# Self-attention of a decoder in groups of four strips, with undivided probabilities, and the score scales of two softmaxes moved to the keys

## The chip, the cores and the metric

The kernel runs on all 8 cores of one Trainium2 chip. Every core runs the same program on its own slice and no core waits for another. The metric is the device time of the slowest core in microseconds (us), as the median of several executions. A profile shows one execution; the times, durations and waits below come from such a profile, and times of instructions are counted from the start of the span of that core.

## What is computed

Two decoder layers, each of self-attention, cross-attention and a feed-forward part with experts, each followed by `x = layernorm(x + part(x))`. The change sits in the first part, the self-attention of layer 0 (the code calls it a0), with B=4 batches, T=256 positions, D=128 features, H=16 heads of 8:

```python
Q = (x @ Wq.T + bq).reshape(Bb, Tt, H, hd).transpose(0, 2, 1, 3)      # K, V alike
scores = jnp.einsum('bhqd,bhkd->bhqk', Q, K) / jnp.sqrt(jnp.float32(hd))
scores = scores + jax.nn.sigmoid(et_gate) * tp + is_gate              # tp: a bias by distance
attn = jax.nn.softmax(scores, axis=-1)
context = jnp.matmul(attn, V)                                         # then reshaped and @ Wo.T + bo
x = _layernorm(x + attention)
```

The second softmax that is touched is that of layer 1's cross-attention (x1), `softmax(q @ k / sqrt(d))` over 319 keys. Only where its factor 1/sqrt(8) is multiplied in changes there.

## The kernel before

All instructions are written out by hand for five engines: PE (TensorE), DVE (VectorE), ACT (ScalarE), POOL (GpSimd) and SP, which only issues DMAs. A list of steps, ORDER, is walked once by each engine; an engine issues what it has to do for a step, in that order, and semaphores tie the engines together. So the list fixes the order on each engine's queue. ORDER is `a0_project`, the first masks, `a0_bias`, the rounds of `attention`, then the string MIDDLE (end of a0, cross-attention x0, feed-forward f0, start of layer 1's d1), then the rounds of d1, x1 and f1. PSUM has 8 banks; `Banks.take` hands a bank to a step of PE and makes it wait until the bank's last user was read.

In a0 each core works on 4 of the 16 heads for all 4 batches, which makes 16 strips s of 256 queries by 256 keys. The queries of batch b lie on partitions 32b to 32b+31, 8 for each of the 4 heads. For a strip the kernel does this:

- `mask` (L1090 on POOL, L1216 on DVE for the first three): a copy of the queries in which all but one head of one batch is zero, QB[:, s].
- `scores` (L577, PE): two products of 128 rows by 256 columns (each fp32 product is two instructions) into one bank.
- `exps` (L1222, DVE): adds the bias, negated, and takes the least over each row; (L932, ACT): exp with that least as its bias, with the sum over the row accumulated as a second output.
- `finish` (L1232, DVE): reciprocal of the sums, and both halves of the strip multiplied by it.
- `turn` (L589, PE): four 128x128 transposes; (L939, ACT): their bank copied to PT.
- `values` (L599, PE), once for four strips: 32 products of 64 columns; (L944, ACT): the result copied to a0_heads.

`a0_out` (L615) multiplies by Wo, then `add`, `var` and `normed` make the layernorm of one of the two tiles q of 128 rows. After that x0 runs per tile: `x0_turn`, `x0_query`, `x0_scores`, and on DVE `x0_biased` (L1358), `x0_less` (L1368). `x0_context` (L627, L1341, L1085) makes the keys and values of x0 from the context; it needs only the weights.

SP loads six packs of weights in order; `LATE` (L77) holds back the fourth until 4 strips have their exps, the fifth until 8, the sixth until 16. The first three are issued together at the start. EARLY (L335) is the number of products of a constant that PE does while it waits for the first pack; `stay_busy` (L545) and `d1_fill` put such products elsewhere.

Of the kernel before, what the change touches and what calls it, by code (L numbers as in the profile page):

```python
# [31 lines left out]
P = 128  # L32
# [22 lines left out]
FIRST_MASKS = 3  # L55
# [21 lines left out]
LATE = {"fourth": 4, "fifth": 8, "sixth": H}  # L77


def attention(kind, items, mask_ahead):  # L80


    rounds = []
    for i in range(-1, items + 3):
        r = []
        if 0 <= i + mask_ahead < items and i + mask_ahead >= FIRST_MASKS:
            r.append(("mask", kind, i + mask_ahead))
        if i + 1 < items:
            r.append(("scores", kind, i + 1))
        if 0 <= i < items:  # L90
            r.append(("exps", kind, i))
        if 0 <= i - 1 < items:
            r.append(("finish", kind, i - 1))
        if 0 <= i - 2 < items:
            r.append(("turn", kind, i - 2))
        if i >= 3 and (i - 3) % G4 == G4 - 1:
            r.append(("values", kind, (i - 3) // G4))
        if r:
            rounds.append(r)
    return rounds  # L100
# [88 lines left out]
scores a0 9, exps a0 8, scores a0 10, turn a0 6, finish a0 7, mask a0 12, exps a0 9, finish a0 8, turn a0 7,  # L189
mask a0 13, scores a0 11, finish a0 9, turn a0 8, exps a0 10, scores a0 12, values a0 1, mask a0 14, exps a0 11,  # L190
turn a0 9, finish a0 10, exps a0 12, mask a0 15, a0_out 0, scores a0 13, finish a0 11, add a0 0, turn a0 10,
scores a0 14, var a0 0, exps a0 13, finish a0 12, turn a0 11, scores a0 15, finish a0 13, exps a0 14, exps a0 15,
turn a0 12, normed a0 0, values a0 2, x0_turn 0, turn a0 13, finish a0 14, finish a0 15, x0_turned 0, turn a0 14,
turn a0 15, values a0 3, x0_query 0, a0_out 1, x0_queried 0, add a0 1, x0_scores 0 0, var a0 1, x0_biased 0 0,
normed a0 1, x0_scores 0 1, x0_turn 1, x0_less 0 0, x0_turned 1, x0_biased 0 1, x0_query 1, x0_exp 0 0, x0_queried 1,
# [20 lines left out]

def first_masks(kind):
    return [("mask", kind, s) for s in range(FIRST_MASKS)]


def order():
    yield ("a0_project",)
# [1400 lines left out]
```

## Time and profile before

| what | value |
|---|---|
| median of 3 runs | 192.08 us (191.98 to 192.29) |
| the profiled execution's own time | 192.35 us |
| its span on the slowest core (7) | 189.7 us; the cores: 187.6 to 189.7 |
| busy, share of the span | PE 89%, PE weight loads 67%, DVE 61%, ACT 44%, POOL 25% |
| a0 stage on core 7 | first strip's `exps` on DVE 11.32, second tile's `add` 49.56 |
| chain that ended last | PE 55%, DVE 12%, issue 11%, POOL 8%, ACT 7%, DMA 5% |

The page gives the busy time of each engine, the span in 40 slices, the chain of work that ended last, the costliest groups of instructions, and the DMAs. The 61% of DVE and the 44% of ACT are means over stages: in a0 both are far higher, which the table of stretches shows. Busy time of PE counts products that are there only to keep it busy.

### The profile page before, as it was taken

The page shows a single profiled execution, that of the slowest core. Times are in us where ns is not written, and L with a number is a line of the kernel's source. Part 1 is how long each engine was busy: PE and PEld are TensorE (multiplying, and loading weights), DVE is VectorE, ACT ScalarE, POOL GpSimd, SP SyncE. Part 2 cuts the span into 40 slices and gives each one's busy share as a digit, 9 for nine tenths or more (in the row PEclk, how much of TensorE's full clock was granted, in tenths as well). Part 3 has the DMA queues.
Part 4 walks back from the last instruction along what each step waited for, and adds up shares of the span by engine and source line. Part 5 has one row for each costly group of instructions (what it writes and reads, how often), then busy time and mean ns, then how long its engine had stood idle before and what let it go on. Part 6 is the DMA issues. An engine that isn't in the chain of part 4 may idle for free.

```text
span 189.7 us, 4407 instructions; the slowest of 8 cores (187.6 to 189.7 us)
## 1 busy us (share of the span) xinstructions
PE 169.2 (89%) x1656; PEld 126.4 (67%) x1656; DVE 116.3 (61%) x371; ACT 84.2 (44%) x205; POOL 46.6 (25%) x68
## 2 busy tenths in 40 slices
PE   7869997987979989899799999999988999779991
PEld 7758876866658989799655533442577466468991
DVE  0188999880578357756268975941235688642853
ACT  2146678874043872231400646467501575632320
POOL 8268195100110101249394000000004000014001
PEclk9999999997999999999999999999999999999998
DMA  5800857008950000000000000000000000000000
GB/s 139 260 17 0 253 198 232 0 3 268 312 183 0 5 0 0 0 3 3 0 5 0 0 0 3 2 0 3 2 0 0 3 0 3 0 3 0 2 0 14
DMA packets 1284, 9.11 MB, mean 48 GB/s; under 512 B 240, under 2 KB 496, under 8 KB 752
## 3 DMA queue, kind: packets, MB, share of 16 engines
q1 hardware_dynamic: 1264, 8.84, 14.7%
q8 instruction: 13, 0.21, 0.5%
q14 instruction: 7, 0.06, 0.1%
HBM read 8.77 MB, written 0.07 MB: 47 GB/s over the span
## 4 chain that ended last, share of the span: by engine, by line
PE 55%; DVE 12%; issue 11%; POOL 8%; ACT 7%; DMA 5%; SPq 0%; POOLq 0%; DVEq 0%; ACTq 0%
PE PS L543 44%; DMA of_third<-in_third 5%; PE PS L595 4%; POOL QB L1105 2%; DVE least L1241 2%; PE PS L845 2%; POOL QB L1110 2%; DVE QB L1363 1%; DVE acc L1414 1%; PE PS L757 1%; PE PS L556 1%; PE PS L779 1%; ACT PT L921 1%; DVE x_mx L1366 1%; ACT PR L935 1%
## 5 line engine op out<-in xcount | busy, mean ns | idle before, releaser
L543 PE MATMUL PS<-of_second 128*128 128x128 f32 x202 | 27.4, 283 | 2.2 <-DVEq L1283 1.1
L543 PEld LDWEIGHTS PS<-of_second 128*128 128x128 f32 x202 | 24.7, 195 | 6.1 <-issue 2.5
L1262 DVE TENSOR_REDUCE d_top<-PS 128x2 f32<-128x512 f32 x32 | 20.1, 686 | 5.4 <-PE PS L543 4.8
L1116 POOL TENSOR_TENSOR rstd<-mv,neghalf 128x1 f32<-128x1 f32 x9 | 5.0, 555 | 73.9 <-DVE mv L1305 73.9
L935 ACT ACTIVATE PR<-PR,least 128x256 f32<-128x256 f32 x32 | 16.0, 501 | 8.8 <-DVE least L1227 8.5
L543 PE MATMUL PS<-QB,d_k 32*128 32x512 f32 x64 | 19.4, 631 | 0.3 <-DVE d_top L1262 0.3
L543 PE MATMUL PS<-QB,d_qs 32*128 32x512 f32 x64 | 19.3, 630 | 0.0
L543 PE MATMUL PS<-k_all,QB 128*128 128x256 f32 x64 | 16.4, 387 | 2.2 <-POOL QB L1096 1.4
L983 ACT ACTIVATE PR<-PS 128x512 f32<-128x512 f32 x16 | 9.1, 597 | 14.8 <-PE PS L543 14.5
L543 PEld LDWEIGHTS PS<-k_all,QB 128*128 128x128 f32 x64 | 11.1, 190 | 4.3 <-POOL QB L1096 1.8
L1236 DVE TENSOR_SCALAR PR<-PR,recip 128x256 f32<-128x256 f32 x32 | 13.4, 459 | 0.6
L921 ACT COPY PT<-PS 128x512 f32<-128x512 f32 (+1 forms) x20 | 11.1, 553 | 2.6 <-PE PS L845 1.5
L1227 DVE CUSTOM_DVE_ANT_0 PR<-PS,bias_neg 128x256 f32<-128x256 f32 x32 | 12.0, 417 | 0.1
L1096 POOL TENSOR_SCALAR QB<-q_neg,of_first 128x256 f32<-128x256 f32 x13 | 12.0, 936 | 0.0
L595 PE MATMUL PS<-of_second,PR 128*128 128x128 f32 x64 | 9.8, 276 | 2.3 <-issue 1.2
L1120 POOL TENSOR_TENSOR rstd<-mv,neghalf 128x2 f32<-128x2 f32 x2 | 1.4, 714 | 42.3 <-DVE mv L1320 42.3
L983 ACT ACTIVATE PT<-PS 128x512 f32<-128x512 f32 x16 | 8.6, 614 | 4.8 <-PE PS L543 4.8
L595 PEld LDWEIGHTS PS<-of_second,PR 128*128 128x128 f32 x64 | 7.3, 140 | 5.1 <-issue 4.3
L543 PEld LDWEIGHTS PS<-QB,d_qs 32*128 32x128 f32 x64 | 6.5, 183 | 5.8 <-issue 4.9
L1105 POOL TENSOR_SCALAR QB<-d_k,d_only 128x128 f32<-128x128 f32 x14 | 8.2, 608 | 5.4 <-DVEq L1438 5.4
L543 PEld LDWEIGHTS PS<-QB,d_k 32*128 32x128 f32 x64 | 6.7, 183 | 3.9 <-DVE QB L1269 2.1
L543 PE MATMUL PS<-fT,of_sixth 128*128 128x128 f32 x72 | 9.1, 276 | 0.0
(211 smaller groups left out, 321.2 us busy)
## 6 DMA issues: line engine op xcount, KB each, us to landing
of_sixth<-in_sixth SPq DMA_DIRECT2D x1, 3456.0 KB, 13.7
of_fourth<-in_fourth SPq DMA_DIRECT2D x1, 2056.0 KB, 10.9
of_fifth<-in_fifth SPq DMA_DIRECT2D x1, 1057.0 KB, 6.2
of_third<-in_third SPq DMA_DIRECT2D x1, 1025.0 KB, 9.5
of_first<-in_first SPq DMA_DIRECT2D x1, 586.0 KB, 6.7
of_second<-in_second SPq DMA_DIRECT2D x1, 320.0 KB, 7.5
d_w<-in_fifth SPq DMA_DIRECT2D x16, 4.0 KB
out<-X SPq DMA_DIRECT2D x1, 64.0 KB, 1.6
```

The lines of the kernel that those rows point to most:

```text
L543: return pe.matmul(o, l, r, start=start, stop=stop, skip_group_check=True)
L595: last = pe.transpose(PS[:, i, kt * T + qt * P:kt * T + (qt + 1) * P], probs(s, qt)[:, kt * P:(kt + 1) * P], ident)
L845: last = pe.transpose(PS[:, i, kb * P:(kb + 1) * P], PR[:, s % RING, kb * P:(kb + 1) * P], ident)
L921: act.copy(dst, src(i)).then_inc(banks.free[i], 1)
L935: last = act.activation(probs(s, qt), probs(s, qt), ACT.Exp, scale=-1.0, bias=least[:, s, qt, 0:1], accum_out=sums[:, s, qt, 0:1])
L983: act.activation(d1_probs(g, kt, i), PS[:, k, :], ACT.Exp).then_inc(banks.free[k], 1)
L1096: pool.tensor_scalar(QB[:, s, :], q_neg[:, 0, :], mask[:, m:m + 1], None, ALU.mult).then_inc(masked_p, 1)
L1105: last = pool.tensor_scalar(d1_km[:, g, j, q * P:(q + 1) * P], d1_k[:, g, q * P:(q + 1) * P], d1_only[:, j:j + 1], None, ALU.mult)
L1116: pool.tensor_tensor(rstd[:, q:q + 1], mv[:, q, 1:2], neghalf[:, :], ALU.pow).then_inc(rstd_new, 1)
L1227: last = dve.tensor_tensor_reduce(out=probs(s, qt), in0=PS[:, i, qt * T:(qt + 1) * T], in1=bias_neg[:, qt, :], scale=1.0, scalar=HIGHEST, ...
L1236: last = dve.tensor_scalar(probs(s, qt), probs(s, qt), recip[:, s, qt, 0:1], None, ALU.mult)
L1262: dve.tensor_reduce(d1_top[:, g % 2, qt, :, at:at + 1].rearrange("p j w -> p (j w)"), PS[:, k, :].rearrange("p (j t) -> p j t", j=2), AX.X ...
```

## The change

- The queries of the four batches already lie on different 32-row strips. A copy QB[:, g] now keeps head g of all four batches, so 4 copies are made instead of 16 (one on DVE, three on POOL, `masked_p`). `a0_four` does the scores of four strips at once, each as products over 32 rows of its own, into four banks.
- The probabilities are no longer divided: `finish` is gone, and so is the accumulated sum of ACT's exp. `a0_output` runs the products of `values` twice, first with ones in place of the values, which gives the sums in the same layout, then with the values. `a0_taken` (DVE) takes the reciprocal of the sums, 64 columns, and multiplies.
- The copies from PSUM after the transposes are split: even strips on DVE, odd ones on ACT.
- The order is now cycles of four strips (`a0_cycle`), and MIDDLE is written anew up to the cross-attention's second tile: the first x0 tile's steps and `x0_context` lie among the last outputs of a0.
- DVE's bias chain moves ahead of the queries; 1/sqrt(8) moves from the queries to the keys, in a0 and x1; `d1_only` is made at the start.
- SP: the third pack waits for the second's arrival, the fourth for 4 strips, the fifth and sixth for the second tile of a0's layernorm. EARLY falls from 16 to 10; 4 such products precede `a0_values` and 3 stand at strip 4's transposes.

```diff
+def a0_cycle(g):
+    h = G4 * (g + 1)
+    steps = [("a0_block", h - 4), ("a0_block", h - 3), ("a0_copy", h - 4), ("a0_copy", h - 3), ("a0_four", g + 1)]
+    if g > 0:
+        steps.append(("a0_output", g - 1))
+    steps += [("a0_block", h - 2), ("a0_block", h - 1)]
+    steps += [(name, h + n) for n in range(G4 - 1) for name in ("a0_least", "a0_exp")]
+    steps += [("a0_least", h + G4 - 1), ("a0_copy", h - 2), ("a0_copy", h - 1)]
+    if g > 0:
+        steps.append(("a0_taken", g - 1))
+    return steps + [("a0_exp", h + G4 - 1)]
...
+a0_block 12, a0_block 13, a0_copy 12, a0_copy 13, a0_out 0, add a0 0, var a0 0, x0_context, a0_output 2, a0_block 14,
+normed a0 0, a0_copy 14, x0_turn 0, x0_turned 0, a0_block 15, a0_taken 2, x0_query 0, a0_copy 15, x0_queried 0, x0_scores 0 0,
+x0_biased 0 0, x0_less 0 0, x0_exp 0 0, a0_output 3, a0_taken 3, x0_scores 0 1, a0_out 1, x0_biased 0 1, add a0 1,
+x0_probs 0 0, x0_placed 0 0, var a0 1, x0_less 0 1, normed a0 1, x0_exp 0 1, x0_turn 1, x0_turned 1, x0_query 1,
+x0_queried 1, x0_scores 1 0, x0_biased 1 0, x0_scores 1 1, x0_less 1 0, x0_probs 0 1, x0_biased 1 1,
...
     yield ("a0_bias",)
+    yield ("a0_four", 0)
+    yield ("a0_values",)
+    for s in range(G4):
+        yield ("a0_least", s)
+        yield ("a0_exp", s)
+    yield ("a0_valued",)
+    for g in range(G4 - 1):
+        yield from a0_cycle(g)
...
+A0_SCORES, A0_TURNS, A0_REST, X0_KV = (0, 1, 2, 7), (3, 4, 6), (6,), (0,)
...
-EARLY = 16
+EARLY = 10
+LATER = 4
...
-                if p in LATE:
-                    sp.wait_ge(exp_new, LATE[p])
+                if p == "third":
+                    sp.wait_ge(arrived["second"], N_IN)
+                if p == LATE[0]:
+                    sp.wait_ge(exp_new, G4)
+                elif p in LATE:
+                    sp.wait_ge(x_new, X_NEW[("a0", 1)])
...
+            def a0_four(g):
...
+                for tt in range(QT):
+                    for b in range(B):
+                        if tt == 0:
+                            places.append(banks.take(pe, ("a0_s", G4 * g + b), A0_SCORES))
+                        rows = slice(STRIP * b, STRIP * (b + 1))
+                        last = mm(PS[:, places[b], tt * T:(tt + 1) * T], QB[rows, g, tt * P:(tt + 1) * P],
+                                  k_all[rows, 0, :])
...
+            def a0_output(g):
+                for j in range(G4):
+                    banks.await_read(pe, ("a0_t", G4 * g + j))
...
+                for o, vals in ((n, None), (0, a0_vals)):
+                    for r in range(RS):
+                        places = slice(PADV - HD * r, PADV - HD * r + STRIP)
+                        for kt in reversed(range(QT)):
+                            for j in range(G4):
+                                s = G4 * g + j
+                                last = mm(PS[STRIP * j:STRIP * (j + 1), i, o:o + n],
+                                          a0_ones[:, places] if vals is None else vals[:, kt, s, places],
+                                          PT[:, s % RING, kt * T + r * n:kt * T + (r + 1) * n],
+                                          r == 0 and kt == QT - 1, r == RS - 1 and kt == 0)
...
-                    last = act.activation(probs(s, qt), probs(s, qt), ACT.Exp, scale=-1.0,
-                                          bias=least[:, s, qt, 0:1], accum_out=sums[:, s, qt, 0:1])
+                    last = act.activation(probs(s, qt), probs(s, qt), ACT.Exp, scale=-1.0, bias=least[:, s, qt, 0:1])
...
+            pool.wait_ge(masked, 1)
+            for g in range(1, G4):
+                pool.tensor_scalar(QB[:, g, :], q_neg[:, 0, :], d1_only[:, g:g + 1], None, ALU.mult).then_inc(masked_p, 1)
...
-            def finish(kind, s):
-                dve.wait_ge(exp_new, s + 1)
-                link(dve.reciprocal(recip[:, s, :, 0], sums[:, s, :, 0]))
-                for qt in range(QT):
-                    last = dve.tensor_scalar(probs(s, qt), probs(s, qt), recip[:, s, qt, 0:1], None, ALU.mult)
-                last.then_inc(probs_new, 1)
+            def a0_taken(g):
+                n = US * AS
+                i = banks.await_full(dve, ("a0_y", g))
+                link(dve.reciprocal(a0_r[:, g % 2, :], PS[:, i, n:2 * n]))
+                dve.tensor_tensor(a0_heads[:, g // 2, :, g % 2, :], PS[:, i, 0:n].rearrange("p (u a) -> p u a", a=AS),
+                                  a0_r[:, g % 2, :].rearrange("p (u a) -> p u a", a=AS), ALU.mult).then_inc(banks.free[i], 1)
...
+def a0_copied_by_vector(s):
+    return s % 2 == 0
```

## Rows read from the trace of the kernel before

**Rows 1.** The cores: span and mean granted TensorE clock.
```profile
core 0: 187.8 us, clock 0.998
...
core 3: 188.8 us, clock 0.991
...
core 7: 189.7 us, clock 0.987
```

**Rows 2.** Stretches, core 7: start:end, length, then PE, PEld, DVE, ACT, POOL busy, clock.
```profile
28.00:32.00 4.00, 2.81 (x19) 2.12 (x18) 3.88 (x14) 3.33 (x11) 3.27 (x4) 1.00 0.73 230
...
44.00:48.00 4.00, 2.96 (x70) 2.77 (x70) 0.00 (x0) 0.94 (x3) 0.00 (x0) 0.60 1.02 339
```

**Rows 3.** Timeline, core 7, strips in a0: start, length, engine, line, operation.
```profile
27.23 0.41 DVE L1227 CUSTOM_DVE_ANT_0 PR<-PS,bias_neg 128x256 f32<-128x256 f32 x1
...
29.06 0.41 DVE L1227 CUSTOM_DVE_ANT_0 PR<-PS,bias_neg 128x256 f32<-128x256 f32 x1
...
29.23 0.63 PE L595 MATMUL PS<-of_second,PR 128*128 128x128 f32 x4 [0.86 <-issue]
...
29.70 1.03 PE L543 MATMUL PS<-k_all,QB 128*128 128x256 f32 x4
...
29.93 1.03 DVE L1236 TENSOR_SCALAR PR<-PR,recip 128x256 f32<-128x256 f32 x2
...
32.49 1.10 PE L543 MATMUL PS<-PT,a_vals 128*32 128x64 f32 x64
```

**Rows 4.** Groups of instructions by form, DVE and ACT: count, busy, mean ns.
```profile
L1254 DVE COPY PT<-PS 128x384 f32<-128x384 f32 x12 | 6.1, 549 | 1.5 <-PE PS L845 1.4
...
L1378 DVE RECIPROCAL x_rs<-PS 128x16 f32<-128x16 f32 x2 | 0.5, 252 | 0.4 <-PE PS L543 0.4
...
L1471 DVE RECIPROCAL x_rs<-PS 128x4 f32<-128x4 f32 x1 | 0.2, 183 | 1.0 <-PE PS L871 1.0
...
L921 ACT COPY PT<-PS 128x512 f32<-128x512 f32 x16 | 9.1, 571 | 1.0 <-PE PS L595 0.8
...
L1039 ACT ACTIVATE sg<-PS 128x256 f32<-128x256 f32 x9 | 3.5, 384 | 7.8 <-PE PS L543 7.8
```

**Rows 5.** Timeline, core 7, later stages: products over 32 rows, four at a time.
```profile
96.06 1.14 PE L543 MATMUL PS<-QB,d_qs 32*128 32x512 f32 x8
...
152.35 0.82 PE L543 MATMUL PS<-QB 32*128 32x319 f32 x8
```

**Rows 6.** Timeline, core 7, end of a0 and start of x0.
```profile
40.03 0.42 DVE L1227 CUSTOM_DVE_ANT_0 PR<-PS,bias_neg 128x256 f32<-128x256 f32 x1
...
45.09 1.94 PE L543 MATMUL PS<-PT,a_vals 128*32 128x64 f32 x64 [1.04 <-ACT PT L921]
...
56.71 0.69 DVE L1363 TENSOR_TENSOR QB<-PS,x_fb 128x512 f32<-128x512 f32 x1 [0.69 <-PE PS L543]
...
64.50 0.37 DVE L1427 TENSOR_TENSOR lam<-of_fifth 128x8 f32<-128x8 f32 x2
```

**Rows 7.** Timeline, core 7, the start, then the same fill on core 3.
```profile
1.05 6.79 PE L543 MATMUL PS<-plain 128*128 128x128 f32 x32 [1.05 <-DVE plain L1178]
...
7.50 0.20 ACT L928 ACTIVATE gates_<-of_first 128x1 f32<-128x1 f32 x1 [5.49 <-DMA of_first<-in_first]
...
7.77 1.07 PE L543 MATMUL PS<-of_first 128*32 128x256 f32 x16
...
11.32 0.42 DVE L1227 CUSTOM_DVE_ANT_0 PR<-PS,bias_neg 128x256 f32<-128x256 f32 x1
...
1.05 5.90 PE L543 MATMUL PS<-plain 128*128 128x128 f32 x32 [1.05 <-DVE plain L1178]
```

**Rows 8.** DMA issues, core 7: KB of each, median us from issue to landing.
```profile
of_sixth<-in_sixth SPq DMA_DIRECT2D x1, 3456.0 KB, 13.7
...
of_fifth<-in_fifth SPq DMA_DIRECT2D x1, 1057.0 KB, 6.2
of_third<-in_third SPq DMA_DIRECT2D x1, 1025.0 KB, 9.5
```

More of the change, by code:

```diff
@@ L72 @@
 PACK_COLS = {p: sum(w for _, w in parts) for p, parts in PACKS.items()}
[L77 to L100, printed above, removed]
+LATE = ("fourth", "fifth", "sixth")
+def a0_cycle(g):
[9 more added lines that the diff above has]
+    return steps + [("a0_exp", h + G4 - 1)]
 TOP_ROW = 2 * HD
@@ L188 @@
 MIDDLE = """
[L189 to L195, printed above, removed]
-x0_less 0 1, x0_probs 0 0, x0_scores 1 0, x0_biased 1 0, x0_placed 0 0, x0_exp 0 1, x0_scores 1 1, x0_less 1 0,
-x0_probs 0 1, x0_biased 1 1, x0_values 0 0, x0_placed 0 1, x0_exp 1 0, x0_values 0 1, x0_heads 0, x0_less 1 1,
+a0_block 12, a0_block 13, a0_copy 12, a0_copy 13, a0_out 0, add a0 0, var a0 0, x0_context, a0_output 2, a0_block 14,
[3 more added lines that the diff above has]
+x0_queried 1, x0_scores 1 0, x0_biased 1 0, x0_scores 1 1, x0_less 1 0, x0_probs 0 1, x0_biased 1 1,
+x0_values 0 0, x0_placed 0 1, x0_exp 1 0, x0_values 0 1, x0_heads 0, x0_less 1 1,
 x0_back 0, x0_backed 0, x0_out 0, x0_probs 1 0, x0_exp 1 1, add x0 0, var x0 0, normed x0 0, x0_placed 1 0,
@@ L214, in middle @@
         yield (name, *(int(a) if a.isdigit() else a for a in args))
-def first_masks(kind):
-    return [("mask", kind, s) for s in range(FIRST_MASKS)]
 def order():
     yield ("a0_project",)
-    yield from first_masks("a0")
     yield ("a0_bias",)
-    rounds = [step for r in attention("a0", H, FIRST_MASKS) for step in r]
-    rounds.insert(rounds.index(("turn", "a0", 1)) + 1, ("a0_values",))
-    rounds.insert(rounds.index(("turn", "a0", 3)) + 1, ("x0_context",))
-    yield from rounds[:rounds.index(("scores", "a0", 9))]
+    yield ("a0_four", 0)
[6 more added lines that the diff above has]
+        yield from a0_cycle(g)
     yield from middle()
@@ L569, in a0_values @@
             def a0_values():
-                i = banks.take(pe, "a0_v", REST)
+                i = banks.take(pe, "a0_v", A0_REST)
+                for _ in range(LATER):
+                    mm(PS[:, i, 0:P], plain[:, :], plain[:, :])
                 for kt in range(QT):
@@ L902, in f1_down @@
                 last.then_inc(banks.full[i], 1)
-            part = {"a0_project": a0_project, "a0_values": a0_values, "scores": scores, "turn": turn, "values": values,
+            part = {"a0_project": a0_project, "a0_values": a0_values, "a0_four": a0_four, "a0_block": a0_block, "a0_output": a0_output,
                     "a0_out": a0_out, "x0_context": x0_context, "x0_turn": x0_turn, "x0_query": x0_query,
@@ L1039, in f1_silu @@
                 act.activation(sg[:, e % F1_AHEAD, :], PS[:, i, 0:HH * P], ACT.Silu).then_inc(sg_new, 1)
-            part = {"a0_project": a0_project, "exps": exps, "table": table, "turn": turn, "values": values, "x0_exp": x0_exp,
+            part = {"a0_project": a0_project, "a0_exp": a0_exp, "a0_copy": a0_copy, "table": table, "x0_exp": x0_exp,
                     "x0_placed": x0_placed, "f0_tanh": f0_tanh, "f0_hidden": f0_hidden, "d1_projected": d1_projected,
```

124 lines of the change are left out of this document (50 added, 74 removed).

## The prediction

> **What bounds the kernel now.** I read the cores first [rows 1]: all eight lie within 2.1 us, so a gain has to reach every core, and the one with the worst luck sets the time. Core 7, the slowest, has a mean clock of 0.987 where core 0 has 0.998. Then the table of stretches [rows 2]. In self-attention (a0) from 28 to 32 us DVE is busy 3.88 of 4.00 us, ACT 3.33, PE 2.81: the stage hangs on DVE, with ACT close behind, and the page's mean of 61% for DVE hides that. The timeline says what DVE does [rows 3]: from the start of one strip's `exps` to the next are 1.83 us (27.23 to 29.06), and in each of these the two multiplications of `finish` take 1.03 us. So the division of the probabilities costs more than half of the period of the engine that bounds the stage. PE's share of a strip is a score of 1.03 us and transposes of 0.63 us, and for four strips 1.10 us of `values` [rows 3]. Third, the end of the stage [rows 2, 6]: from 44 to 48 us the granted clock falls to 0.60 on the mean, and the last `values` takes 1.94 us where the one at 32.49 took 1.10.
>
> I measure the stage from the first strip's `exps` on DVE, 11.32 [rows 7], to `x0_biased 1 0`, the first big DVE step of x0's second tile, 56.71 [rows 6]. From there on the order of the steps is the same in both kernels. The stretch is 45.4 us: 28.7 until the last strip's `exps` (40.03, rows 6), and a tail of 16.7.
>
> **The new work of four strips, engine by engine.** PE: `a0_four` has 16 instructions of 256 columns over 32 rows, as many columns as the 8 of 512 in d1, which took 1.14 us [rows 5]. Bounds: 0.82, the other row there, and 4.1, four times today's 1.03, if the row groups did not run side by side. I take 1.14, the same count of columns. Four transposes of strips in a row I take at 0.5 each, a little under the 0.63 of one that stands alone [rows 3], so 2.0. `a0_output` is twice the 64 instructions of `values`: 2.2 [rows 3]. Sum 5.3 us.
>
> DVE: four times `a0_least`, unchanged, 0.70 of issue each (two instructions of 0.41 that overlap a little, rows 3): 2.8. Two copies of 512 columns: 384 columns take 0.55 [rows 4], so 0.65 each, between 0.55 and 0.73 (in proportion): 1.3. `a0_taken`: the reciprocal takes 0.183 for 4 columns and 0.252 for 16 [rows 4], 5.8 ns a column, so 0.53 for 64 (at least 0.25), and 0.3 for the product and the wait between: 0.8. Sum 4.9.
>
> ACT: an exp of 256 columns without the accumulated sum as Silu's 0.384 [rows 4], 0.77 a strip: 3.1. Two copies at 0.57 [rows 4]: 1.1. Sum 4.2.
>
> So the period of four strips goes from 4 x 1.83 = 7.3 us to about 5.4, and the bound from DVE to PE, with DVE 0.4 behind. What was removed is far larger than the gain: `finish` had up to 16 x 1.03 = 16.5 us of DVE, and the scores had 16 x 1.03 us of PE where the fours take 4.6, but the sums by products put 1.1 us per four strips back on PE.
>
> **Walking the order.** I laid the steps on the engines' queues with these durations; 0 is the start of the first `a0_four`. First `a0_least` 1.2, strips 0 to 3 done with exps at 5.1; second `a0_four` 5.0 (after values and two transposes); third 10.2, because the transposes of strip 5 need the bank that DVE's copy of strip 2 frees at 9.7, behind four `a0_least`; fourth 15.6; last strip's `a0_least` 18.9. Then PE runs without much waiting: transposes 12 and 13 at 20.0, `a0_out 0` 21.0, `x0_context` 22.1, output 2 to 24.9, transposes 14, x0's turn, transposes 15 and query to 27.4, x0's first scores to 28.9, output 3 to 31.1, scores 0 1 to 32.0, `a0_out 1` to 33.1. DVE, behind `x0_biased 0 1`, adds at 33.5; `normed a0 1` 35.2; turn, copy, query, copy, scores: `x0_biased 1 0` at 38.1. From the first `a0_least` that is 36.9 us, against 45.4: 17.7 until the last strip (11.0 less), and a tail of 19.2 (2.5 more, as two doubled outputs and the first x0 tile's work lie in it; the low clock of core 7 goes). Gain 8.5. I take 1.0 back for some ten handoffs at 0.1 that the walk does not have: 7.5.
>
> By a rule of the Trainium skill (TensorEngine Tiling (Array Packing), Key Properties) a change of tiling mode drains the engine, which speaks against a cycle that goes from full transposes to 32-row scores to 32-column outputs. Rows 5 leave 0.29 us over per group beside the time in proportion to columns; with two more changes per cycle and four cycles that would be at most 2.3 us, half of it already in the 1.14.
>
> **The start.** Today PE's fill of 32 instructions sets it on every core: it ends at 7.84 on core 7 and 6.95 on core 3, and the projections follow at 7.77 though the first pack was there at 7.5 [rows 7]. The fill runs at 0.212 us for 128 columns on core 7, where later four instructions of 256 take 1.03 [rows 3], 0.13 for 128, so the clock is at its lower level, 1.2 GHz, until about then; on core 3 part of it is faster. After the change 20 instructions end at about 5.3. The projections then start on the landing of the first pack: between 5.3 and 7.5. They and the first `a0_four` may run at 1.2 GHz: 1.1 us more each. On the other side the bias chain, which today ends just before 11.32, is now done by DVE ahead of the queries. With the pack at 6.5 and the low clock: keys ready 9.3, `a0_four` 9.4, first `a0_least` 10.9. Bounds 9.3 (pack at 5.4, full clock) and 12.3. I take 10.9: gain 0.4.
>
> **Edits at no cost, and what hides them.** The scales on the keys ride in instructions that exist. POOL's three masks, ten fewer than it makes today, are due at the second `a0_four`, 5 us after the first. The third pack, issued on the second's landing at about 8, lands near 14 (as long as the fifth, of like size, rows 8); the first who needs it on a path is `a0_out 0`, near 30. POOL waits for it after the masks, with nothing urgent behind. `x0_context` with its product on POOL has its old durations in the walk; its keys are ready three us before x0's first scores. The fourth pack is due 50 us later. The fifth [rows 8] is now issued at `normed a0 1`, 2.6 us before `x0_biased 1 0`; the lambda step needs it 7.8 us after that (56.71 to 64.50, rows 6), so it has 10.4 us and took 6.2: a slack of 4.2, if the sixth, issued right behind, does not hold it up.
>
> **Sum.** Core 7's span 189.7, stage -7.5, start -0.4, and +0.5 because another core's disturbance now decides (core 3 at clock 0.991 is a microsecond slower than core 0, rows 1): 182.3. The execution took 192.35 for its span, 2.6 more, and is 0.27 above the median: 182.3 + 2.6 - 0.3 = **184.6 us**.
>
> **Rivals.** (1) *Early start at full clock*: the first pack lands by 5.4 everywhere and no handoffs are lost: -1.6 -1.0 -0.5, 181.5. For it: the third pack no longer loads beside it. Against: less fill. (2) *The clock stays low into the first cycle.* PE's work up to the third `a0_four` is some 8 us (two fours, values with fill, five transposes, the three fills), doubled +8, less the 2.5 that PE waits there and what the start has: +4, 188.6. For it: core 7's fill is slow to its end. The Trainium skill (TensorE: Matmul & The Clock Gate, What's actually happening) has the throttled state as the default, which activity releases; rows 7 agree, and by that rule a third less fill speaks for this rival. (3) *The fifth pack is held up* by the sixth: both are 4513 KB; at 3456 KB in 13.7 us [rows 8] they land after 17.9 us, 7.5 late: 192.1, no change. Against: today the first pack was there at 7.5 [rows 7], though the third, issued a microsecond behind it, took 9.5 [rows 8] and so landed at about 11. (4) *Slower: PE stays at 1.2 GHz through the cycles.* Place: the three cycles, where PE is the new bound with 5.3 us of work for four strips. At half the clock a cycle is 10.6, 5.3 more, so from one and a half cycles on the gain is gone; all three give 184.6 + 16 = 200. The stretch at 44 to 48 [rows 2, 6] shows that PE's waits of about a microsecond can bring the clock down here. Against: PE is busier than today in each cycle. (5) *The row groups run one after the other*, so the change does not do what it says: +3 us per four, +12, 196. Rows 5 speak against it.
>
> **How the numbers follow.** Forecast (182.5 to 187) 0.60; early start 0.13; low clock at first 0.18; fifth pack 0.03; slower by (4) 0.04, by (5) 0.02. A measurement of this kernel can tell about 0.2% from no change. Faster 0.91, within 0.2% 0.03, slower 0.06. The range 181.0 to 189.0 takes in the early start and most of the low clock, whose price could be above or below +4, and leaves the rest out.
>
> **What would show it.** After: starts of successive `a0_four` 5.2 to 5.6 us apart with PE busy nearly throughout; a group of 16 instructions at 1.1 us; first `a0_least` near 10.9 and `x0_biased 1 0` near 49; exps of 0.38 without a second instruction; the lambda step not waiting for the fifth pack; everything after it shifted alike. Wrong if the clock row shows a low stretch inside the cycles, or if DVE's copies are what PE waits for in every cycle.

## The result and the profile after

The kernel after takes 185.14 us, the median of its runs, and the kernel before, beside it, 192.19: a ratio of 0.9627, 95% interval 0.9603 to 0.9651, so 3.7% or 7.05 us faster. The forecast was 184.6. Executions in which the cores of a die show a lower granted clock, as one further one of the kernel after did (194.85 us, two cores at 0.87), are left out of this ratio and of those below.

The profiled execution took 185.0 us. The head of its page, with busy times, granted clock by slices, the queue of instruction packets (count, MB, share of the DMA engines) and shares of the chain that ended last:

```profile
span 183.2 us, 4825 instructions; the slowest of 8 cores (180.1 to 183.2 us)
...
PE 161.6 (88%) x1914; PEld 120.4 (66%) x1914; DVE 110.4 (60%) x336; ACT 75.7 (41%) x161; POOL 37.6 (21%) x61
...
PEclk9979999999999999999999999999999999999999
...
q8 instruction: 16, 0.26, 0.6%
...
PE 49%; DVE 22%; issue 13%; POOL 7%; ACT 4%; DMA 3%; POOLq 0%; DVEq 0%; ACTq 0%
```

The cores of the same execution, two of eight, which answer to [rows 1]:

```profile
core 0: 180.6 us, clock 0.995
...
core 6: 183.2 us, clock 0.989
```

Seven cores end within 1.2 us of each other, and core 6 sets the time, 1.9 us behind the next. It has to be read beside a core whose clock stayed up in self-attention, called undisturbed below, as core 7 had to be before.

The table of stretches of core 6 (columns as in [rows 2]):

```profile
8.00:12.00 4.00, 3.83 (x27) 3.21 (x27) 2.38 (x13) 1.09 (x3) 3.88 (x5) 0.57 0.74 262
...
16.00:20.00 4.00, 2.83 (x25) 2.23 (x27) 3.77 (x18) 3.46 (x9) 0.00 (x0) 1.00 0.78 280
20.00:24.00 4.00, 4.00 (x155) 3.56 (x154) 2.92 (x17) 2.89 (x8) 0.00 (x0) 1.00 0.61 253
...
44.00:48.00 4.00, 3.00 (x34) 2.45 (x25) 2.12 (x6) 1.48 (x3) 1.31 (x2) 1.00 0.00 0
```

From 20 to 24 us, in the cycle with an output, PE and DVE have changed places against [rows 2]: PE is busy all of the 4.00 us and DVE 2.92. From 16 to 20 us, in the cycle without one, they have not: DVE 3.77, PE 2.83. The low stretch before the end of a0 (0.60) is gone; the one that is left lies at 8 to 12 us.

One cycle on core 6, from one `a0_four` to the next (L1218 `a0_least`, L1228 DVE's copy of a turned strip, L596 a transpose), which answers to [rows 3]:

```profile
19.81 1.15 PE L536 MATMUL PS<-k_all,QB 32*128 32x256 f32 x16
20.89 1.10 PE L536 MATMUL PS<-PT,a_ones 128*32 128x64 f32 x64
21.09 0.42 DVE L1218 CUSTOM_DVE_ANT_0 PR<-PS,bias_neg 128x256 f32<-128x256 f32 x1 [1.31 <-PE PS L536]
...
21.80 1.08 PE L536 MATMUL PS<-PT,a_vals 128*32 128x64 f32 x64
...
22.81 1.53 PE L596 MATMUL PS<-of_second,PR 128*128 128x128 f32 x12
...
23.84 0.69 DVE L1228 COPY PT<-PS 128x512 f32<-128x512 f32 x1
24.45 0.55 DVE L1233 RECIPROCAL a_r<-PS 128x64 f32<-128x64 f32 x1
24.59 0.66 PE L596 MATMUL PS<-of_second,PR 128*128 128x128 f32 x4 [0.24 <-DVE PT L1228]
25.18 1.15 PE L536 MATMUL PS<-k_all,QB 32*128 32x256 f32 x16
```

The period is 5.37 us here, 5.25 in the cycle without an output (the one before), and the same to 0.02 on all other cores; on core 0 PE is busy 5.12 us of the one and 4.08 of the other. The order ties the period into a ring: the four, eight instructions of `a0_least` 0.345 apart, DVE's copy, transposes of one strip, the next four. DVE waits 1.31 us for PE at one place of the ring, and PE 0.24 us for DVE's copy at the other.

The start on core 6, to be read beside [rows 7]:

```profile
1.05 4.39 PE L536 MATMUL PS<-plain 128*128 128x128 f32 x20 [1.05 <-DVE plain L1176]
...
6.33 1.07 PE L536 MATMUL PS<-of_first 128*32 128x256 f32 x16 [0.88 <-DMA of_first<-in_first]
...
8.17 1.86 PE L536 MATMUL PS<-k_all,QB 32*128 32x256 f32 x16 [0.77 <-DVE QB L1188]
...
10.09 0.42 DVE L1218 CUSTOM_DVE_ANT_0 PR<-PS,bias_neg 128x256 f32<-128x256 f32 x1 [1.61 <-PE PS L536]
```

On core 6 and three more cores the first pack now sets the start, and PE waits 0.17 to 0.88 us for it; on the other four it is there at 4.7 to 5.0 us, ahead of the end of the fill. On core 6 the first four take 1.86 us at the lower clock (0.57 on the mean from 8 to 12 us); on the other seven they take 1.15 and the first `a0_least` comes at 8.24 to 9.20.

The tail on core 6, beside [rows 6]:

```profile
28.86 0.42 DVE L1218 CUSTOM_DVE_ANT_0 PR<-PS,bias_neg 128x256 f32<-128x256 f32 x1
...
33.66 2.03 DVE L1307 TENSOR_SCALAR X<-y,mv,rstd 128x128 f32<-128x128 f32 x1
33.70 1.91 POOL L1094 TENSOR_TENSOR x_kb<-x_k,of_first 128x1024 f32<-128x1024 f32 x1
35.50 0.44 PE L536 MATMUL PS<-PT,a_vals 128*32 128x64 f32 x17 [1.21 <-issue]
...
49.78 0.69 DVE L1361 TENSOR_TENSOR QB<-PS,x_fb 128x512 f32<-128x512 f32 x1 [1.29 <-PE PS L536]
...
57.22 0.37 DVE L1425 TENSOR_TENSOR lam<-of_fifth 128x8 f32<-128x8 f32 x2
```

Two things in it were not foreseen. `normed a0 0`, 0.35 us elsewhere, takes 2.03, exactly beside GpSimd's product of the keys. And output 2 breaks off ahead of its last 17 records, with no engine named as releaser, for 1.21 us here and 0.66 to 0.94 on the others, on all eight cores at the same record.

So, from slowest core to slowest core: first `a0_least` 11.32 to 10.09, -1.2; from there to `x0_biased 1 0` 45.4 to 39.7, -5.7; the rest 133.0 to 133.4, +0.4: -6.5 in the span. Between undisturbed cores (core 0 of each) the stretch goes from 44.0 to 38.2, -5.8.

### The profile page after: what moved, and what is told of

It reads as the page before. It is cut to its first block, busy times and chain, and to the rows that moved or that the text cites. A ratio compares the mean times of both kernels' runs of the same rounds, so it can differ in the third digit from the quotient of the medians.

```text
span 183.2 us, 4825 instructions; the slowest of 8 cores (180.1 to 183.2 us)
## 1 busy us (share of the span) xinstructions
PE 161.6 (88%) x1914; PEld 120.4 (66%) x1914; DVE 110.4 (60%) x336; ACT 75.7 (41%) x161; POOL 37.6 (21%) x61
## 4 chain that ended last, share of the span: by engine, by line
PE 49%; DVE 22%; issue 13%; POOL 7%; ACT 4%; DMA 3%; POOLq 0%; DVEq 0%; ACTq 0%
PE PS L536 41%; DVE PR L1218 4%; DVE least L1239 4%; DMA of_first<-in_first 3%; POOL QB L1103 3%; PE PS L596 2%; POOL QB L1108 2%; PE PS L849 2%; PE PS L549 2%; DVE QB L1361 2%; DVE acc L1412 1%; PE PS L761 1%; PE PS L783 1%; DVE x_mx L1364 1%; POOL rstd L1114 1%
## 5 line engine op out<-in xcount | busy, mean ns | idle before, releaser
L536 PE MATMUL PS<-QB,d_k 32*128 32x512 f32 x64 | 18.9, 631 | 0.3 <-DVE d_top L1260 0.3
L939 ACT ACTIVATE PR<-PR,least 128x256 f32<-128x256 f32 x32 | 13.5, 497 | 6.5 <-DVE least L1218 6.5
L1218 DVE CUSTOM_DVE_ANT_0 PR<-PS,bias_neg 128x256 f32<-128x256 f32 x32 | 11.3, 421 | 4.3 <-PE PS L536 4.3
L596 PE MATMUL PS<-of_second,PR 128*128 128x128 f32 x64 | 9.1, 280 | 1.7 <-DVE PT L1228 1.6
L596 PEld LDWEIGHTS PS<-of_second,PR 128*128 128x128 f32 x64 | 7.0, 142 | 3.2 <-DVE PT L1228 2.3
L536 PEld LDWEIGHTS PS<-fT,of_sixth 128*128 128x128 f32 x72 | 8.5, 192 | 0.0
L849 PE MATMUL PS<-of_second,PR 128*128 128x128 f32 x48 | 7.8, 286 | 0.8 <-DVE QB L1244 0.5
L1008 ACT ACTIVATE PR<-PS,least 128x319 f32<-128x319 f32 x16 | 7.1, 529 | 2.9 <-DVE least L1239 2.9
L1239 DVE TENSOR_REDUCE least<-PS 128x1 f32<-128x319 f32 x16 | 6.7, 483 | 2.6 <-PE PS L536 2.6
L536 PE MATMUL PS<-fT,of_fourth 128*128 128x128 f32 x64 | 8.3, 278 | 0.0
```

The source lines that it names most:

```text
L536: return pe.matmul(o, l, r, start=start, stop=stop, skip_group_check=True)
L596: last = pe.transpose(PS[:, i, kt * T + qt * P:kt * T + (qt + 1) * P], probs(s, qt)[:, kt * P:(kt + 1) * P], ident)
L849: last = pe.transpose(PS[:, i, kb * P:(kb + 1) * P], PR[:, s % RING, kb * P:(kb + 1) * P], ident)
L939: last = act.activation(probs(s, qt), probs(s, qt), ACT.Exp, scale=-1.0, bias=least[:, s, qt, 0:1])
L1008: act.activation(PR[:, s % RING, 0:X1K], PS[:, i, 0:X1K], ACT.Exp, scale=-1.0, bias=least[:, s, 0, 0:1]).then_inc(banks.free[i], 1)
L1218: last = dve.tensor_tensor_reduce(out=probs(s, qt), in0=PS[:, i, qt * T:(qt + 1) * T], in1=bias_neg[:, qt, :], scale=1.0, scalar=HIGHEST, ...
```

## The experiments

Each is an edit of the kernel after, timed beside the kernel before on its own chip, so ratios to that are what is compared; the kernel after has 0.9627. Where a median moves by less than a per cent, stretches of undisturbed cores in the traces decide: on the kernel after 17.8 us from the first to the last instruction of `a0_least` ("cycles"), and 20.4 to 20.6 from there to `x0_biased 1 0` ("tail").

**The division alone undone**

```diff
+    steps += [("a0_finish", h - 2), ("a0_finish", h - 1), ("a0_block", h - 2), ("a0_block", h - 1)]
...
+                    last = dve.tensor_scalar(probs(s, qt), probs(s, qt), recip[:, s, qt, 0:1], None, ALU.mult)
...
-                for o, vals in ((n, None), (0, a0_vals)):
+                for o, vals in ((0, a0_vals),):
...
-    return s % 2 == 0
+    return False
```

> The division alone is undone: the sums come with the exps again, DVE multiplies every strip by their reciprocals ahead of its transposes, ScalarE makes all copies of the turned strips, and the product with ones is gone; strips in fours, start and order stay. Theory (the gain is DVE's time in the cycle): DVE has four a0_least at 0.70 and four divisions at 1.03 to 1.1 per four strips, so the starts of a0_four are 7.2 to 7.8 us apart instead of 5.3, three times; the tail pays two divisions and saves two halves of an output. About +7 us, 191 to 193. Rival (the gain lies in the start and in the new order of the steps): at most +3, under 188.5. Rival (PE is what bounds the cycle, and the product with ones only moved the load to it): the periods stay under 6, 185 to 187.

Measured: 196.9 us, ratio 1.0135 (1.0024 to 1.0247). The starts of `a0_four` on core 0:

```profile
16.42 2.09 PE L542 MATMUL PS<-k_all,QB 32*128 32x256 f32 x16
24.30 2.09 PE L542 MATMUL PS<-k_all,QB 32*128 32x256 f32 x16
```

7.88 us apart, a little over the 7.2 to 7.8 of the theory, and 7.90 to the next; on the seven cores whose third four took 1.15 the last period is 7.26 to 7.73. Core 4, with the best clock (0.991), spans 188.3 us, 7.9 more than core 4 of the kernel after. The median went beyond the expected 193 because PE, idle more of each cycle, ran stretches at 1.2 GHz (2.09 for a four, granted clock 0.50 from 16 to 20 us on core 0), down to a mean of 0.937 on core 2. With DVE dividing, row groups, new start and new order together bring nothing: core 4 of the kernel before spans 187.9. The copies that ScalarE takes back with this edit were not tried by themselves.

**The scores alone undone**

```diff
-                        last = mm(PS[:, places[b], ...], QB[rows, g, ...], k_all[rows, 0, :])
+                        last = mm(PS[:, places[b], ...], QB[:, G4 * g + b, ...], k_all[:, 0, :])
...
```

> The scores alone are undone: each strip has its own masked queries again and its scores are made over all 128 rows, strip by strip; the division stays off, with the product with ones, the start and the order. DVE makes four masks ahead of the first scores (1.0 us more), GpSimd twelve. Theory (each part of the change needs the other: without row groups PE has four scores at 1.03, four transposes at 0.5 and an output of 2.2 per four strips): the group takes 4.1 us instead of 1.15, the two periods with an output become 8 to 8.6, the one without 6 to 6.6, and the first and last four cost 1 to 3 more: +8 to +10 us, 193 to 195, no better than the kernel before. Rival (the gain is the division alone, and PE's longer scores hide beside DVE's steps): periods under 6, +2 us or less, 187.

Measured: 191.97 us, ratio 0.9977 (0.9949 to 1.0006): the kernel before. On core 3:

```profile
14.67 3.62 PE L536 MATMUL PS<-k_all,QB 128*128 128x256 f32 x16
...
20.54 3.62 PE L536 MATMUL PS<-k_all,QB 128*128 128x256 f32 x16
...
27.95 3.62 PE L536 MATMUL PS<-k_all,QB 128*128 128x256 f32 x16
```

The four strips take 3.62 us (the 4.1 expected was four times a lone strip), the periods are 5.9 and 7.4, both a little under the expected, and so is the time. PE is busy in all of them (5.87 of 5.87 and 7.41 of 7.41 us on core 3), so the twelve masks on GpSimd are not what holds these cycles. Each half of the change, undone by itself, costs all of the gain: without row groups PE takes the period that DVE gave up.

**The order within the four**

```diff
-                for tt in range(QT):
-                    for b in range(B):
+                for b in range(B):
+                    for tt in range(QT):
```

> Only the order of the 16 score products is changed: both halves of a strip, then the next strip, so that neighbours use the same 32 rows and columns of banks in turn by pairs. Theory (different row groups run side by side, and only so do the scores cost 1.15 us): pairs of the same rows run one after the other, the group takes between 1.15 and twice that or more, up to 4.1; the first strip is there earlier, the last later, so a cycle gets longer by 0 to 3 us, less what DVE's pace hides (DVE takes 0.70 per strip). I expect 2.0 for the group, a cycle longer by 0.3, and +1 us in all. Rival (a group's time goes by its columns alone, whichever rows follow each other): 1.15 again and no change within 0.3 us.

Measured: 185.16 us, ratio 0.9624; the fours take 1.17 us on every core and the cycles 17.8. My expectation of 2.0 fell, and the rival holds: neighbours on the same 32 rows cost nothing here.

**A quarter of the product with ones**

```diff
-                    for r in range(RS):
+                    for r in range(RS if vals is not None else 1):
...
```

> Three quarters of the product with ones are left out, so the sums, and with them the probabilities, are other numbers; a0_output has 40 instructions instead of 64 in each of its two halves' sum, 0.8 us of PE less per four strips. Theory (the cycle is a loop through DVE: scores, four a0_least, copy, transposes, scores): periods 5.1 to 5.3, 0.0 to 0.2 less in each; the two outputs in the tail give 0.8 to 1.6. So 183.5 to 184.5. Rival (PE's work bounds the cycle, as the prediction has it): two periods shorter by 0.6 to 0.8 as well, 182.0 to 183.0.

Measured: 184.61 us, ratio 0.9561 (0.9505 to 0.9618). Core 0:

```profile
11.99 1.15 PE L536 MATMUL PS<-k_all,QB 32*128 32x256 f32 x16
...
17.24 1.15 PE L536 MATMUL PS<-k_all,QB 32*128 32x256 f32 x16
...
22.60 1.15 PE L536 MATMUL PS<-k_all,QB 32*128 32x256 f32 x16
```

5.25 and 5.36 again, to the hundredth, though PE has 0.8 us less to do per output: PE's work does not set the period. In the cycle with an output PE only waits longer for DVE's copy, 0.91 us. The tail falls by 0.4, half of the least that was expected, to 19.9.

**The copy ahead**

```diff
-    if g > 0: steps.append(("a0_output", g - 1))
-    steps += [("a0_block", h - 2), ("a0_block", h - 1)]
+    steps += [("a0_block", h - 2), ("a0_block", h - 1)]
+    if g > 0: steps.append(("a0_output", g - 1))
...
+    for n in range(G4 - 1):
+        steps += [("a0_least", h + n), ("a0_exp", h + n)] + ([("a0_copy", h - 2)] if n == 1 else [])
```

> In the cycle the transposes of the last two strips of four stand ahead of the output, and DVE's copy of the first of them behind its second a0_least instead of behind its fourth. Theory (the loop through DVE's copy sets the cycle): the first period, without an output, falls from 5.25 to 4.5; the two with an output, where PE's own work is close behind, from 5.3 to about 5.1. In all -1.1 us, 184.0. Rival (PE's work sets it): the first period a little shorter, the others the same, 184.6 or more. Rival (the tail is set by something that does not depend on when the last four begins): 185.1.

Measured: 184.48 us, ratio 0.9575 (0.9518 to 0.9632). Core 0:

```profile
12.46 1.15 PE L537 MATMUL PS<-k_all,QB 32*128 32x256 f32 x16
...
16.84 1.40 PE L537 MATMUL PS<-k_all,QB 32*128 32x256 f32 x16
...
22.25 1.15 PE L537 MATMUL PS<-k_all,QB 32*128 32x256 f32 x16
```

The period without an output falls from 5.25 to 4.38, as expected. The one with an output is 5.41 where 5.1 was expected. PE waits for DVE's copy no more and is busy all of the 5.41 us; 0.25 of them are a four of 1.40 instead of 1.15, and what stretches it is not shown. So each reading holds for one cycle: without an output the ring sets the period; with an output PE's own work lies right behind the ring, and neither less work for PE nor an open ring makes that cycle shorter by itself. Cycles 17.6, tail 19.8 to 20.3; the interval of the ratio overlaps that of the kernel after.

**GpSimd's product behind the norm**

```diff
-var a0 0, x0_context, a0_output 2, a0_block 14, normed a0 0, a0_copy 14,
+var a0 0, a0_output 2, a0_block 14, normed a0 0, x0_context, a0_copy 14,
```

> x0_context is moved behind normed a0 0 (behind output 2 and the turn of strip 14 for PE), so that GpSimd's product of the keys by heads, 1.91 us, starts when normed a0 0 is over. Theory (DVE's step from SBUF to SBUF stood still while GpSimd's product ran): normed a0 0 takes 0.35 us instead of 2.03, and the product lies beside DVE's copies out of PSUM, which keep their 0.69. PE was at work in the meantime and its next need of DVE comes with x0_queried, so the time moves little: 0 to -0.4 us, 184.7 to 185.2. Rival (normed a0 0 is long for another reason, such as the late rstd): 2.03 again. Rival (whatever DVE does beside GpSimd's product gets longer): the copy of strip 14 takes over 1 us, and the time is 0.5 us or more longer.

Measured: 186.93 us, ratio 0.9682 (0.9633 to 0.9732). Core 0:

```profile
31.35 0.35 DVE L1307 TENSOR_SCALAR X<-y,mv,rstd 128x128 f32<-128x128 f32 x1 [0.69 <-POOL rstd L1114]
...
34.88 0.69 DVE L1228 COPY PT<-PS 128x512 f32<-128x512 f32 x1
34.93 1.90 POOL L1094 TENSOR_TENSOR x_kb<-x_k,of_first 128x1024 f32<-128x1024 f32 x1 [2.74 <-DVE x_vb L1345]
...
40.19 0.77 PE L536 MATMUL PS<-PT,a_vals 128*32 128x64 f32 x41 [0.70 <-issue]
```

The cause of the 2.03 is shown: apart from the product the norm takes 0.35, and the copy out of PSUM keeps its 0.69 beside it. On the time I was wrong. DVE's steps of `x0_context` stood ahead of the copy of strip 14 and held it up, and a second break appeared in output 3: tail 22.3 to 23.0.

**The third pack not held back**

```diff
-                if p == "third":
-                    sp.wait_ge(arrived["second"], N_IN)
```

> The third pack is issued at once again and no longer waits for the second. Theory (the new start is worth little): the first pack lands 0.3 to 1.0 us later on the slower cores, the first a0_least too, and the rest is shifted alike: 185.3 to 186.2. Rival (much of the gain comes from the start, which the prediction put at 0.4 and the trace at about 1 us or more): +1.5 us or more, 186.6 to 188. Rival (the fill ends later than the pack lands on most cores anyway): no change, 185.1.

Measured: 188.91 us, ratio 0.9784 (0.9728 to 0.9840): 1.6% or 3 us, which is the rival and a little beyond it. Core 2:

```profile
6.36 1.94 PE L534 MATMUL PS<-of_first 128*32 128x256 f32 x16 [0.67 <-DMA of_first<-in_first]
...
8.89 2.09 PE L534 MATMUL PS<-k_all,QB 32*128 32x256 f32 x16 [0.59 <-ACT k_all L932]
...
17.93 2.09 PE L534 MATMUL PS<-k_all,QB 32*128 32x256 f32 x16
```

The pack itself is only up to 0.7 us later at its worst (4.5 to 7.0 us, against 4.7 to 6.3). What costs is that PE is slow: up to the second cycle projections and fours of core 2 take 1.8 times as long, and its cycles take 22.1 us instead of 17.8; core 1 loses 1.2 in the same way. I read this as 1.2 GHz, as the durations are those of the stretches with a low clock elsewhere (2.09 for a four, above). The clock row itself does not show it: it reads 1.00 on core 2 from start to end. The other six have cycles of 17.8 to 18.0, but in each execution the slowest core ended at 185.7 us or later.

**Two fill products more**

```diff
-EARLY = 10
+EARLY = 12
```

> Two fill products more ahead of the projections, 4 records of 0.2 us. Theory on the pause in output 2 (PE stands 0.7 to 1.2 us ahead of the same last 17 products of output 2 on all cores, while no other engine is waited for; it waits for its own instructions, which come in by packets of a fixed count): the pause is ahead of the last 21 products. Rival (the pause hangs on a buffer, a bank or a copy): ahead of the last 17 again. On the time: the fill now ends at about 6.2 us, near the landing of the first pack (5.9 to 6.3), so nothing is lost on late cores and up to 0.5 us on early ones; if the clock of the core whose first scores took 1.86 us was low because PE stood idle for 0.9 us, such cores get rarer. 184.7 to 185.5.

Measured: 185.81 us, ratio 0.9643 (0.9598 to 0.9689): no change that can be told. All eight cores had their first four at 1.15. The break on core 0:

```profile
33.02 0.53 PE L536 MATMUL PS<-PT,a_vals 128*32 128x64 f32 x21 [0.93 <-issue]
```

Ahead of the last 21 records on all eight cores: four records more at the start, four records earlier.

**The fourth output ahead of x0's first scores**

```diff
-x0_query 0, a0_copy 15, x0_queried 0, x0_scores 0 0, x0_biased 0 0, x0_less 0 0, x0_exp 0 0, a0_output 3, a0_taken 3,
+a0_copy 15, x0_query 0, x0_queried 0, a0_output 3, a0_taken 3, x0_scores 0 0, a0_out 1, x0_biased 0 0, add a0 1, ...
```

> The order behind the cycles is changed: output 3 and a0_out 1 come ahead of the first x0 scores of tile 0, and x0's steps of tile 0 fill the waits of the second tile's norm, turn and query. Theory (what ends last in the tail is the chain output 3, taken, a0_out 1, add, norm, turn, query, scores of the second tile, with PE behind x0's first scores): output 3 starts about 1.5 us earlier and x0_biased 1 0 1.0 to 2.0 us earlier, of which the x0 stage keeps at least half, as DVE is short there: 183.3 to 184.5. Rival (DVE's sum of steps sets the tail, in whatever order): within 0.3 us of 185.1. Rival (the changed order was what paid in the tail; less of tile 0 is done ahead): +0.5 us or more.

Measured: 186.90 us, ratio 0.9661 (0.9603 to 0.9720), tail 21.8 to 23.3 instead of 20.4 to 20.6: my theory fell. Core 1:

```profile
33.22 0.44 PE L536 MATMUL PS<-PT,a_vals 128*32 128x64 f32 x17 [0.66 <-issue]
...
39.47 0.76 PE L536 MATMUL PS<-PT,a_vals 128*32 128x64 f32 x38 [1.58 <-issue]
```

Output 3, moved close behind output 2, is broken off for 1.58 us on top of the 0.66, which eats the lead that it had (its start came 27.1 us behind the first `a0_least` here, 28.3 on core 0 of the kernel after). I read from this that part of what the new order of the tail is worth is that it keeps dense runs of short products apart; no run shows that part by itself.

**Copy ahead, no fills in the tail; then the context ahead too**

```diff
-BUSY = {("a0_block", 4): 3, ("x0_turn", 0): 2, ("x0_turn", 1): 4, ("x0_query", 0): 2, ...
+BUSY = {("a0_block", 4): 3, ("x0_turn", 1): 4, ...
 # the second kernel also:
-a0_copy 13, a0_out 0, add a0 0, var a0 0, x0_context, a0_output 2,
+a0_copy 13, x0_context, a0_out 0, add a0 0, var a0 0, a0_output 2,
```

> Copy and transposes ahead in the cycle as in the earlier run (there 0.2 us less to the last a0_least and about 0.6 less behind it), and besides the four fill products ahead of x0's first turn and first query are gone. Theory (PE sets the tail here, and these fills, 0.44 and 0.55 us of its time, stand on its path): x0_biased 0 0 comes 0.6 to 1.0 us earlier than with the copy ahead alone, x0_biased 1 0 as well: 183.3 to 184.2. Rival (something behind the fills, a landing of DVE's copy or ScalarE's, ends later than they do): within 0.2 us of the run with the copy ahead. Rival (the fills keep the clock up): a granted clock under 0.9 behind 33 us, and 185 or more.

> As the run without fills, and x0_context ahead of a0_out 0 instead of behind it, so that GpSimd's product of the keys lies beside DVE's add and statistics and ends as normed a0 0 begins. Theory (GpSimd's product holds DVE's steps from SBUF to SBUF): normed a0 0 takes 0.35 us and ends 0.5 to 0.9 us earlier; what gets longer is bn_stats of y, if it too goes from SBUF. With the fills gone x0's first turn waits for it, so x0_biased 0 0 comes 0.2 to 0.6 us earlier than without this step: 183.0 to 184.0. Rival (a0_out 0, which goes later by x0_context's 0.7 us, and the rstd behind the product on GpSimd set the end of normed as late as now): no change against the run without fills.

Measured: 182.84 us, ratio 0.9526 (0.9474 to 0.9578), for the first, which beats both kernels; 184.08 us, 0.9547 (0.9491 to 0.9602) for the second. The first against the copy ahead alone on core 0: `x0_biased 1 0` comes 37.23 us behind the first `a0_least`, 0.13 earlier; on the mean of all cores it is 0.25. The fills were 1.0 us of PE, but PE now waits for DVE's copy, 0.34 us here, and on this core its break is longer (0.93 instead of 0.66):

```profile
31.61 0.44 PE L537 MATMUL PS<-PT,a_vals 128*32 128x64 f32 x17 [0.93 <-issue]
...
33.52 0.49 PE L537 MATMUL PS<-x_xT,of_third 128*128 128x128 f32 x2 [0.34 <-DVE PT L1229]
```

So the theory on the fills is mostly wrong and its first rival nearly right. The intervals of the two ratios overlap, so the step from 0.9575 to 0.9526 is not told from chance; against the kernel after the whole is. In the second kernel the norm takes 0.35 on all cores and the tail is 19.2 to 19.7 instead of 19.6 to 19.9. The two medians don't tell them apart.

**The fewest fills**

```diff
-LATER = 4
+LATER = 0
-BUSY = {("a0_block", 4): 3, ("x0_turn", 1): 4, ...
+BUSY = {("x0_turn", 1): 4, ...
```

> As the last run with the context ahead, and besides without the four fill products ahead of a0's values and the three ahead of the turn of strip 4: 14 records fewer ahead of output 2. Theory on the pause (PE's instructions come in packets of a fixed count): it stood ahead of the last 17 records of output 2, with four records more ahead of the last 21, so now it stands ahead of the last 3, and is up to 0.4 us shorter, as PE has 14 records more to do before it. Theory on the time: the cycles are set by DVE's and PE's work, not by the fills, so the first a0_least to the last stays at 17.6 us on cores whose clock was up at the first scores; 182 to 183.5. Rival (the fills hold the clock over the wait for the first exps): 1.9 to 2.1 us for the second or third a0_four on several cores, and 185 or more. Rival on the pause: ahead of the last 17 again.

Measured: 187.79 us, ratio 0.9740 (0.9689 to 0.9791). Core 4:

```profile
12.60 2.09 PE L537 MATMUL PS<-k_all,QB 32*128 32x256 f32 x16
...
24.50 0.87 PE L537 MATMUL PS<-PT,a_vals 128*32 128x64 f32 x47 [2.77 <-issue]
...
27.10 2.00 PE L537 MATMUL PS<-k_all,QB 32*128 32x256 f32 x16
...
37.64 0.30 PE L537 MATMUL PS<-PT,a_vals 128*32 128x64 f32 x3 [0.99 <-issue]
```

The break stands ahead of the last 3 records on all eight cores, as expected. On the time the rival holds, in part by its own way, the lower clock in fours of cores 1, 4, 6 and 7 (1.84 to 2.09 us), and for the larger part by one I had not named: a new break of 1.9 to 2.8 us in output 0 on five cores (0.6 on a sixth). Cores 0 and 2 have it, 1.94 and 2.22 us, with a clock row of 1.00. Cores 3 and 5, without that break, have cycles of 17.3 us, better than any.

## Why the forecast held, and where it did not

**Held.** The sizes of the parts: a four 1.15 (1.14 taken), an output 1.10 + 1.08 (2.2), the reciprocal 0.55 (0.53), DVE's copy 0.69 (0.65), periods 5.25 and 5.36 (5.4). Counted as in the walk, to the start of the last strip's `a0_least`, the cycles take 17.5 us on an undisturbed core where it had 17.7, and with the tail 38.2 where walk and handoffs had 37.9. The tail alone, counted so, is 20.7 where the walk had 19.2: the 1.0 taken for handoffs went there. Of the 2.3 us that changes of tiling were put at as the most, none shows at the four: between transposes and output it takes 0.01 more than was taken. The lambda step (57.22) does not wait for the fifth pack, and everything behind is shifted alike. ScalarE was mis-sized a little: its exps come 0.42 apart (six in 2.51), not 0.385.

**"The bound from DVE to PE"** is the step that failed. The prediction named the sign: wrong if DVE's copies are what PE waits for in every cycle. PE does wait for L1228 in every cycle, 1.07 us once and 0.24 twice, and instead of "busy nearly throughout" it is busy 4.08 of the 5.26 us without an output. Cutting PE's work left the periods as they were, and moving the copy shortened that one to 4.38. What holds the cycle is the ring through DVE's copy; PE's own work comes out as the bound only with an output and when the ring is opened, at 5.41. The walk had the ring in it (the copy of strip 2 behind four `a0_least`), so the number was right while the summary named the wrong cause.

**The stage, -7.5**, is the mis-sized term of the sum: -5.7. The forecast subtracted the walk from core 7 of before, whose stage had a low clock near its end, and allowed 0.5 for another core's disturbance. Core 6 of after lost 1.5 against core 0 in the same stretch: 0.9 in the cycles, 0.6 in the tail, where its breaks and waits are longer. On undisturbed cores the stage gives 5.8, and there the walk came out 0.3 too short.

**`x0_context` "has its old durations in the walk"**: its own steps had, but its product on GpSimd made `normed a0 0` 1.68 us longer. On the time this cost little, as PE had output 2 to do. The walk also lacked the break in output 2, 0.66 us at least.

**The start, -0.4**, measured -1.2 on the slowest cores and -1.7 on core 0. The first pack was there at 4.7 to 6.3 us where 6.5 was taken, and the first four took 1.15 on seven cores. The way from the pack to the first `a0_least` was mis-sized as well: 3.1 us on core 0 (5.90 to 9.02) where the bound at full clock had 3.9. Holding back the third pack was given one clause in the first rival; undone, it costs 3 us, nearly half of the gain. That is the second rival, the clock that stays low into the first cycle, as far as durations show a clock: priced at +4, and the hit core's cycles are 4.2 longer. On core 6 of the kernel after it came true in part: 0.7 us in the first four and 0.9 in the cycles. On the other seven the first `a0_least` was even ahead of the first rival's 9.3, though the pack was there by its 5.4 on four of them only, and its further gains did not come.

**The sum.** Slower than forecast: the stage by 1.8 and the rest by 0.4. Faster: the start by 0.8, the allowance of 0.5, which lies in the stage, and what is outside the span, 1.8 instead of 2.6. With the profiled execution 0.14 under the median where 0.3 over was taken, these make the 0.5 by which 184.6 missed 185.14; the terms partly cancelled. Of the other rivals, row groups one after the other (5) is refuted by the 1.15 and by the order within the four, PE at 1.2 GHz through all cycles (4) by a clock of 1.00 on core 6 from 12 to 52 us, and the fifth pack (3) by its landing 7.3 us after the issue.

## What to carry to other kernels

Walk the order, do not compare sums: when two engines have nearly the same work per cycle (4.9 and 5.3 us here), what sets the period is the ring that the order ties between them, and moving one copy ahead shows it. When work is taken off one engine, ask what the next one has: undone alone, either half of this change cost all of its gain. Where the two are as close as here, one cycle can hang on the ring and the next on the work as well. A transfer held back for the one that starts the work can be worth more than its landing time: 3 us here for 0.7, by the pace of PE in the first stretch.

## What the runs showed of the hardware

**GpSimd's product holds up DVE's step between SBUF tiles.** 2.03 us beside it, 0.35 apart from it; a copy out of PSUM keeps 0.69. The Trainium skill (SBUF — State Buffer, section "SBUF: two separate sides") says that a DVE instruction that needs the shared port pair and a GpSimd one exclude each other for a whole instruction; these numbers agree, as the DVE step ends 0.08 us behind the product. Which of the two began first is not shown: their records start 0.04 us apart.

**PE seems to run out of instructions in dense runs of short products.** The break keeps its place in the count of records: with 4 more ahead of it, it comes 4 earlier in output 2, ahead of the last 21 instead of 17; with 14 fewer, ahead of the last 3, which was expected before the run. With `x0_context`, four records, moved behind it, it comes 5 later, ahead of the last 12, so other instructions seem to count too. With the product with ones cut (48 records fewer in each output) it stands ahead of the last one, which, counted from output 0 on, is 2 x 128 + 64 + 47 = 367 records in the kernel after and 2 x 80 + 16 + 63 = 239 there: 128 earlier. Each record comes with a weight load, so that is 256 instructions. The queue of instruction packets has 16 of 0.26 MB in all, 16 KB each, where the kernel before had 13. The Trainium skill (Advanced Engine Details and Errata, section "ISA Cache") gives lines of 16 KB, 256 instructions; the runs agree.

**A pack that is landing delays such a packet.** In the run with the fewest fills the break in output 0 falls into the landing of the fourth pack. These stretches of core 4 (last three columns: clock, DMA share, GB/s) show it:

```profile
16.00:20.00 4.00, 3.26 (x30) 2.44 (x31) 3.55 (x17) 3.73 (x10) 0.00 (x0) 1.00 1.02 308
20.00:24.00 4.00, 1.74 (x85) 1.46 (x84) 2.63 (x13) 3.77 (x10) 0.00 (x0) 1.00 0.35 97
```

DMA is full to 20 us, the instruction packet comes between 22 and 23 us when the pack has all but landed, and PE goes on at 24.50. On cores 3 and 5, which have no such break, this packet came between 12 and 14 us, when the pack (issued at 13.1 and 13.3) had hardly begun. That the pack is the cause is argued from this order of events; no run moved the pack.

**The clock at the start.** What lets it stay low was not settled, and the clock row does not help there: it reads 1.00 over the fill of every core, where 20 products take 4.39 us on core 6, while eight of the same take 1.16 later on core 0. So for the fill, as for the run without the hold-back, the lower clock is read from durations. PE stood 0.67 us for the first pack on core 2 without the hold-back and its projections took 1.94, but 0.86 on core 5 of that run and 0.88 on core 6 of the kernel after, and the projections of both took 1.07.
